# Four logs of the step sizes spread over two slots, with one table for logs and exponentials loaded ahead of them

**Profile.** The page is one execution under the profiler, slowest core; times in us unless marked ns, Lnnn a source line. Parts: engine busy times, 40 slices in busy tenths (PEclk is TensorE's granted clock), DMA queues, the critical chain, the costliest instruction groups (busy, mean ns, idle before and its releaser), DMA issues.

```text
span 1141.5 us, 14935 instructions
## 1 busy us (share of the span) xinstructions
PE 1057.1 (93%) x5072; PEld 752.7 (66%) x5072; DVE 1041.8 (91%) x1248; ACT 707.3 (62%) x1162; POOL 967.2 (85%) x531
## 2 busy tenths in 40 slices
PE   6989987989999999989999999998999999999767
PEld 4767765667567885666658786665757786555444
DVE  5599999999999999899999999899999999788895
ACT  5667657776665875577564867577575765455440
POOL 3568998999988898799978898989997899879961
PEclk9989998999999999999999999999999999999878
DMA  4647662632334544243324554343334352335310
GB/s 145 209 156 256 204 223 84 226 123 95 112 117 151 187 174 148 102 157 138 96 79 171 175 185 166 86 159 135 102 94 148 139 181 79 121 120 171 127 53 37
DMA packets 46550, 160.66 MB, mean 141 GB/s; under 512 B 5355, under 2 KB 5611, under 8 KB 37004
## 3 DMA queue, kind: packets, MB, share of 16 engines
q1 hardware_dynamic: 46332, 159.66, 41.1%
q10 hardware_dynamic: 144, 0.07, 0.0%
HBM read 135.33 MB, written 24.38 MB: 140 GB/s over the span
## 4 chain that ended last, share of the span: by engine, by line
PE 40%; DVE 27%; POOL 14%; issue 11%; ACT 6%; DMA 2%; SPq 0%; DVEq 0%; POOLq 0%; ACTq 0%
DVE sb_h L1145 15%; PE pj L1206 11%; PE hT L1498 9%; PE pj L1407 7%; POOL sb_dBu L879 7%; DVE sb_yT L1063 6%; PE pj L1441 3%; PE pj L1472 3%; POOL sb_yT L837 2%; PE pj L1516 2%; PE pj L1224 2%; POOL sb_un L808 1%; ACT dA L647 1%; DVE sb_un L955 1%; POOL sb_u L823 1%
## 5 line engine op out<-in xcount | busy, mean ns | idle before, releaser
L879 POOL TENSOR_TENSOR sb_dBu<-sb_v,sb_bb 128x1024 f32<-128x1024 f32 x254 | 602.4, 2383 | 51.0 <-DVE sb_h L1145 32.6
L1145 DVE TENSOR_TENSOR_SCAN sb_h<-dA,sb_dBu 128x512 f32<-128x512 f32 x512 | 596.0, 1204 | 24.0 <-POOL sb_dBu L879 12.5
L647 ACT ACTIVATE dA<-sb_delta,sb_apar 128x512 f32<-128x512 f32 x510 | 345.8, 689 | 243.4 <-DVE sb_h L1145 240.5
L1206 PE MATMUL pj<-sb_x_hi,sb_w_sp 128*128 128x512 f32 x1208 | 340.8, 405 | 16.5 <-DVE sb_un L955 12.6
L1498 PE MATMUL hT<-sb_ident,sb_h 128*128 128x128 f32 x2048 | 287.7, 282 | 50.4 <-DVE sb_yT L1063 38.8
L1498 PEld LDWEIGHTS hT<-sb_ident,sb_h 128*128 128x128 f32 x2048 | 241.8, 145 | 136.7 <-issue 47.1
L1206 PEld LDWEIGHTS pj<-sb_x_hi,sb_w_sp 128*128 128x128 f32 x1208 | 218.1, 190 | 79.0 <-issue 24.2
L1063 DVE SCALAR_TENSOR_TENSOR sb_yT<-hT,sb_cs,sb_yT 128x512 f32<-128x512 f32 x335 | 237.0, 731 | 32.0 <-PE hT L1498 31.9
L837 POOL TENSOR_TENSOR sb_yT<-sb_yT,sb_part 128x512 f32<-128x512 f32 x141 | 181.0, 1283 | 41.7 <-ACT sb_part L750 41.4
L750 ACT ACTIVATE sb_part<-hT,sb_cs_act 128x512 f32<-128x512 f32 x141 | 96.3, 683 | 119.5 <-PE hT L1498 116.8
L1206 PE MATMUL pj<-sb_x_lo,sb_w_sp 128*128 128x512 f32 x604 | 164.4, 394 | 0.0
(11 more groups left out here) (143 smaller groups left out, 785.8 us busy)
## 6 DMA issues: line engine op xcount, KB each, us to landing
sb_w_sp<-w_cache SPq DMA_DIRECT2D x55, 1024.0 KB, 4.8
sb_ring<-w_ring SPq DMA_DIRECT2D x67, 512.0 KB, 3.8
sb_bb<-b_rows SPq DMA_DIRECT2D x128, 256.0 KB, 3.7
w_cache<-sb_w_sp SPq DMA_DIRECT2D x19, 1024.0 KB, 4.9
sb_xio<-x SPq DMA_DIRECT2D x7, 1024.0 KB, 7.2
out<-sb_xio SPq DMA_DIRECT2D x3, 1024.0 KB, 5.8
sb_xio<-x SPq DMA_DIRECT2D x4, 256.0 KB, 3.5
out<-sb_xio SPq DMA_DIRECT2D x4, 256.0 KB, 2.0
```

What stands on the lines that cost most here:

```text
L647: nc.scalar.activation(dA[g % 2][:, :], delta[:, j, :], ACT.Exp, scale=apar[:, j, n:n + 1]).then_inc(dA_done, 1)
L879: nc.gpsimd.tensor_tensor(dBu[:, dbu_buffer(s), :, :], v[:, j:j + 2, :], bb[:, i % B_RING, :].unsqueeze(1).to_broadcast([P, 2, T]), ALU.mu ...
L1145: nc.vector.tensor_tensor_scan(h[:, i % 2, 2 * part + e, :], dA[g % 2][:, :], dBu[:, dbu_buffer(s), e, :], 0.0, ALU.mult, ALU.add).then_in ...
L1206: done = nc.tensor.matmul(bank[:, :], w[:, kk * P:(kk + 1) * P], xs[:, kk, :], start=(p == 0), stop=(p == len(products) - 1))
```

**Old kernel.**

| | before |
|---|---|
| median of 3 runs | 1142.87 us (1142.78 to 1146.88) |
| profiled execution, its own time | 1143.25 us |
| span of its trace | 1141.5 us |
| TensorE matmul (PE) busy | 1057.1 us, 93% |
| VectorE (DVE) busy | 1041.8 us, 91% |
| GpSimd (POOL) busy | 967.2 us, 85% |
| ScalarE (ACT) busy | 707.3 us, 62% |
| mean granted TensorE clock | 0.976 |

**Reference program.**

```python
xn = _layernorm(x)
u, gate = split(xn @ W_in.T); u = silu(conv(u) + conv_b)
dt, Bm, Cm = split(u @ Wx.T)               # each through _rmsnorm
delta = softplus(dt @ Wdt.T + dt_bias)     # [T, 1024]
def step(state, xs):
    d_t, B_t, C_t, u_t = xs
    dA = exp(d_t[..., None] * A)
    state = dA * state + (d_t * u_t)[..., None] * B_t[:, None, :]
    return state, einsum('bdn,bn->bd', state, C_t)
s = ((ys + u * D_param) * silu(gate)) @ W_out.T
ffn = (silu(xn @ w_gate.T) * (xn @ w_up.T)) @ w_down.T
out = x + s * silu(ffn)
```

**Change tried.** The logs of tiles 4 and 5 stay in slot 12, and those of tiles 6 and 7 go to slot 13, behind that slot's decays. Ahead of them, in slot 12, the program now names the table that holds both the logarithm and the exponential. Nothing else is touched.

```diff
                     if s == S_Z1 + 7:
-                        for j in range(JH, KD):
+
+                        nc.scalar.preload_act_table_set("natural_log_exp_and_others")
+                    if s in (S_Z1 + 7, S_Z1 + 8):
+                        for j in (JH, JH + 1) if s == S_Z1 + 7 else (JH + 2, JH + 3):
                             softplus_log(b, j, v)
```

**Estimate beforehand.** TensorE was taken to set the pace in slots 12 to 15; 0 to 0.1 us lost per sequence against perhaps a few tenths gained meant nothing measurable: 1142.6 us, range 1140.2 to 1144.8 us.

**After the run.** New time over old: 0.9955, so close to no change.

The changed kernel took 1139.81 us, the median of 8 runs (1136.13 to 1142.02), against 1145.25 us for the kernel before in 8 runs beside them. The ratio is 0.9955, with a 95% interval of 0.994 to 0.997: 5.2 us faster, between 3.4 and 6.9. The profiled execution took 1139.58 us, with a span of 1137.8 us and a mean granted clock of 0.971.

The account below looks back on a forecast made before the run.

Parts of the forecast that it names:

- that the wait vanishes, and nearly its worth: Slot 13 of each sequence: the scans' 1.09 us wait for dA vanishes, at most 4.4 us if all set the end.
- TensorE sets the pace: Slots 12 to 15 of each sequence: TensorE works without a gap, two slots of 3.63 us each, never stopping for VectorE's wait.
- the moved load uses up the slack: Slot 14's tanh: the 1.28 us return load puts VectorE's step on S about 0.2 us later, the whole 0.22 us slack.
- 1.1 us of logs fewer in front of the decays: Slot 13: with logs in two pairs, its decays no longer have 1.1 us of logs, nor a load, in front.

**Why the prediction was wrong.**

The prediction was 1142.6 us from 1142.87 us, no measurable change, because TensorE was said to set the pace where the change acts, slots 12 to 15 of each sequence. Measured were 1139.81 us against 1145.25 us beside it, a ratio of 0.9955 (0.994 to 0.997).

**The main cause.** With the table that holds both functions loaded ahead of the logs, no table load stands in front of the decays dA of slot 13, and VectorE's scans there no longer stand still for them: 1.09 us in each of the last three sequences, 0.48 us in the first. In the last three VectorE then works without a wait up to slot 22 and sets the pace. Between the starts of the scans of slots 12 and 22, the profiled execution took 45.92, 39.32, 39.33 and 39.32 us in the four sequences before, and 44.80, 38.14, 38.15 and 38.15 us after. That is 1.12 + 1.18 + 1.18 + 1.17 = 4.65 us, inside the measured gain of 3.4 to 6.9 us. With a scan of 1.08 us that nobody reads put on VectorE in slot 13 of the changed kernel, the time was 1142.37 us, a ratio to the kernel before of 0.9989 (0.9973 to 1.0005): most of the gain, and perhaps all, was gone.

GpSimd is a rival, since it too is busy nearly all the time here (38.40 of the 39.30 us between slots 12 and 22 of the second sequence before). But VectorE never waits for its products dBu there in the last three sequences, and the added scan gave it no work. In the first sequence VectorE does wait for GpSimd, 3.6 us in that stretch before and 3.1 us after, so the gain of 1.12 us is there only in part VectorE's own. TensorE's granted clock was 1.00 in this stretch in all four sequences, before and after; it isn't the cause.

**Right: that the wait vanishes, and nearly its worth.** The prediction expected the wait of 1.09 us to vanish and put its worth, if it all set the end, at 4.4 us. The trace after has no wait for dA in slot 13, and the slot is 1.17 us shorter in the last three sequences. In the first the wait was only 0.48 us and the slot is 0.57 us shorter; the scans of slots 15 and 17 also come 0.5 us sooner there, taken together. That the sum of 4.4 us comes close to 4.65 is in part luck: four times 1.09 overstates the waits, 3.75 us in all, and a slot gained a little more than its wait.

**Wrong: TensorE sets the pace.** This was the step that failed: the prediction gave the wait no worth because TensorE never stopped for it. It was read from two slots of 3.63 us with no gap, and they are there. But TensorE kept working because it had a lead from the slots before; up to slot 11 it was VectorE that waited for transposes (0.61 us in slot 10 and 0.85 us in slot 11 of the last sequence). TensorE needs 2 x 3.63 = 7.26 us for two slots, VectorE 4.14 + 3.49 = 7.63 us. So the lead shrank by 0.37 us in each pair, and with VectorE 1.09 us late as well it was used up at slot 15: in the second sequence TensorE started slots 15, 17, 19 and 21 late by 0.3 to 0.4 us each. In the changed kernel only slot 21 has such a step. Busy time hides this. Two rows of the windows view for the second sequence of the kernel before, the first from the scans of slot 12 to those of slot 22, the second from slot 15 to slot 25 (start:end, length, then busy us and instructions of TensorE's matmuls, its weight loads, VectorE, ScalarE and GpSimd; granted clock, DMA share, GB/s):

```profile
381.40:420.70 39.30, 39.22 (x214) 32.34 (x212) 38.21 (x46) 28.49 (x52) 38.40 (x24) 1.00 0.52 184
396.00:432.00 36.00, 34.52 (x189) 27.82 (x189) 36.00 (x45) 25.39 (x44) 35.77 (x22) 1.00 0.51 178
```

Up to slot 22 TensorE's matmuls look busy almost throughout, 39.22 us, holds included, and VectorE lacks just the 1.09 us of its wait. Once the wait is past, VectorE is busy for all of the 36.00 us; TensorE, for 34.52 us, has its idle time at the end, behind slot 22, where it waits 1.36 us for VectorE. What decides is the added work: with four products more on TensorE in slot 18 of the changed kernel, 0.9 us in each sequence and 3.6 us in all, the kernel took 1139.04 us, a ratio of 0.9951 (0.9932 to 0.9971), the same as the changed kernel. TensorE had that room.

The Trainium skill, Perfetto Trace Analysis, "Identifying the Most-Contended Engine", calls matmul busy share a poor measure of how close a kernel is to roofline and occupancy a fair one for VectorE. The trace agrees: matmuls at 39.22 of 39.30 us were not the limit here, and VectorE at 36.00 of 36.00 us was.

**Wrong: the moved load uses up the slack.** The prediction paired the feed-forward tanh of slot 14 in the last sequence, at 921.49 us, which the return load now precedes, with VectorE's step on the feed-forward block (S) at 922.05 us, and found a slack of 0.22 us that the load would use up. That step belongs to slot 13: ScalarE works one slot ahead of VectorE. The step that reads this tanh stood at 925.53 us, 3.46 us after its end at 922.07. After the change the tanh ends at 917.83 and its reader starts at 919.90, still 2.07 us of room. The load is free there: VectorE does not wait for that tanh in the trace.

**Not foreseen: spreading the logs over two slots does nothing.** The prediction counted 1.1 us of logs fewer in front of the decays as part of what removes the wait. With the common table loaded ahead and all four logs left in slot 12, the kernel took 1137.48 and 1137.99 us in two sets of runs, ratios of 0.9939 and 0.9942, beside 0.9939 for the changed kernel in the second set. With the logs in two pairs and no table named it took 1148.23 us, a ratio of 1.0035 (1.0022 to 1.0048): the program then got 16 loads around the logs where it had 8, and VectorE waited 0.94 and 0.85 us in slots 13 and 14 of the second sequence. The table that is named does the work, since it holds the exponential and so takes the load out from between the logs and the decays.

The Trainium skill, ScalarE: Activation LUTs, "Table sets: the hidden batching unit", has one load for a logarithm followed by an exponential when the set with both is active. The trace agrees: with that set named, no load stands before the decays of slot 13.

**What stays open.** The two sets of runs of the changed kernel give gains of 5.2 us (3.4 to 6.9) and 7.0 us (4.9 to 8.9). The scans account for 4.65 us in the trace of the first and for 4.8 us in that of the second, just under its interval; where the rest comes from is not shown. Single executions scatter by more than the gain: those of the kernel before took 1141.79 to 1149.77 us over all sets. Two sources show in the profiled executions, both away from the change. The first scan starts up to 1.9 us apart. And from slot 22 of the last sequence to its slot 63 the changed kernel took 161.99 us in one execution and 158.83 us in another; just ahead of slots 36 and 37, which took 1.7 us longer in the first, between 1000 and 1004 us, its granted clock was 0.59, against 1.00 in the other. That the clock made them longer was not tested. The kernel before took 160.03 us there. So the spans of one profile of each, 1141.5 and 1137.8 us, differ by 3.7 us only because 1.2 us at the start and 2.0 us lost at the end stand beside the 4.65 us.

**What to carry to other kernels.**

An engine without gaps may be living on a lead. Compare what each engine needs for a whole period (here 7.26 us on TensorE and 7.63 us on VectorE for two slots), and follow the waits to where the lead ends before a wait elsewhere is called free. When one engine runs a slot ahead of another, pair a result with its reader by the program's counters, not by nearness in time. Where logs and exponentials alternate, name the table with both, and let the load that remains fall ahead of a function whose reader comes late; look at that before spreading the work over slots.

**What the runs showed of the hardware.**

- A hold of TensorE can show as no idle time at all: the pitch of its slots went from 3.63 to 4.00 us while the row of the transposes only grew from 1.03 to 1.15 us. Differences of starts showed it; idle times did not.
- A switch of tables around the logs cost ScalarE 1.31 us from the end of one function to the start of the next: with the logs in two pairs and no table named, the second pair of logs began at 388.73 us, right after the decays that ended at 387.41 and the load from 387.43. The Trainium skill, ScalarE: Activation LUTs, "What ACT_TABLE_LOAD costs", states about 1283 ns for the load and about 1380 ns of drain besides, 2.66 us for every switch. The load agrees, 1283 ns in every one here. The drain does not: the whole switch is 1.31 us in these rows, and the measurement decides.
